# Relay product on GpSimd from weights in SBUF; low part of the key operand ahead of the scores, LSTM output's addition behind them

## What was changed

VectorE now writes the relay's normalised weights to a tile of their own in SBUF, `relay_weight`, and the three places' weights to PSUM as before. GpSimd multiplies the relay value by them (`weigh_relay`) into `mix[:, 3]`, ahead of its additions; VectorE's `weigh` does the three places only. The split of `xd` moves forward on both engines: on ScalarE ahead of the split of att and of h2, on VectorE ahead of the products. VectorE's `add_lstm` moves from ahead of the products to behind the split of att.

```diff
@@ -86,6 +86,7 @@
         top = sb("top", [2, HH])
         total = sb("total", [2, HH])
         scale = sb("scale", [2, HH])
+        relay_weight = sb("relay_weight", [2, HH])
 
 
         q_hi, q_lo = sb("q_hi", [3, KT, P], f32r), sb("q_lo", [3, KT, P], f32r)
@@ -143,8 +144,8 @@
         prod_done, summed = sem("prod_done"), sem("summed")
         topped, shifted, exp_done, totalled, inverted, weighed = (
             sem(n) for n in ("topped", "shifted", "exp_done", "totalled", "inverted", "weighed"))
-        mix_done, mix_pair, mix_pair2, att_done, att_turned = (
-            sem(n) for n in ("mix_done", "mix_pair", "mix_pair2", "att_done", "att_turned"))
+        mix_done, mix_pair, relay_mixed, mix_pair2, att_done, att_turned = (
+            sem(n) for n in ("mix_done", "mix_pair", "relay_mixed", "mix_pair2", "att_done", "att_turned"))
         att_hi_done, att_lo_done, o_mm = sem("att_hi_done"), sem("att_lo_done"), sem("o_mm")
         lstm_mm, gates_done, forgot, gained, cell_done, tanh_c, new_h_done, turned, h2_done = (
             sem(n) for n in ("lstm_mm", "gates_done", "forgot", "gained", "cell_done", "tanh_c", "new_h_done",
@@ -270,9 +271,20 @@
                 nc.gpsimd.tensor_tensor(q_lo[:, i % 3], X[:, :, pair_columns(i)], q_hi[:, i % 3].bitcast(f32),
                                         ALU.subtract).then_inc(q_lo_done, 1)
 
+            def weigh_relay(u):
+                i, h = divmod(u, 2)
+                if u == 0:
+                    pool.wait_ge(ad_done, 3)
+                pool.wait_ge(weighed, 2 * i + 1)
+                wait(pool, att_done, u)
+                w = relay_weight[:, h].unsqueeze(2).broadcast_to([P, HH, HEAD_DIM])
+                nc.gpsimd.tensor_tensor(by_head(mix[:, J:J + 1]), w, by_head(relay_d[:, h:h + 1]),
+                                        ALU.mult).then_inc(relay_mixed, 1)
+
             def add_places(u):
                 pool.wait_ge(mix_done, u + 1)
                 nc.gpsimd.tensor_tensor(mix[:, 0], mix[:, 0], mix[:, 1], ALU.add).then_inc(mix_pair, 1)
+                pool.wait_ge(relay_mixed, u + 1)
                 nc.gpsimd.tensor_tensor(mix[:, 2], mix[:, 2], mix[:, 3], ALU.add).then_inc(mix_pair2, 1)
                 wait(pool, att_turned, u - 1)
                 pool.wait_ge(mix_pair, u + 1)
@@ -299,6 +311,7 @@
                     less_condition(i)
                 u = step_of(slot, MIX)
                 if u is not None:
+                    weigh_relay(u)
                     add_places(u)
                 t = step_of(slot, FOLD)
                 if t is not None:
@@ -449,14 +462,15 @@
                 u = step_of(slot, KEYS)
                 if u is not None:
                     keep_keys(u)
+                i = pair_ended(slot)
+                if i is not None:
+                    split_xd(i)
                 u = step_of(slot, TURN)
                 if u is not None:
                     split_att(u)
                 if t is not None:
                     keep_h2(t)
-                i = pair_ended(slot)
                 if i is not None:
-                    split_xd(i)
                     split_q(i)
                 if slot == 1:
                     split_w(wq_hi[:], stage_q, ld_wq, wq_hi_done)
@@ -529,25 +543,23 @@
                 dve.wait_ge(totalled, i + 1)
                 nc.vector.reciprocal(scale[:], total[:]).then_inc(inverted, 1)
                 dve.wait_ge(inverted, i + 1)
-                alpha = ps_w[:, 0:2 * (J + 1) * HH].rearrange("p (s j h) -> p s j h", s=2, j=J + 1)
-                nc.vector.tensor_tensor(alpha, weight[:], scale[:].unsqueeze(2).broadcast_to([P, 2, J + 1, HH]),
+                wait(dve, relay_mixed, 2 * i)
+                nc.vector.tensor_tensor(relay_weight[:], weight[:, :, J], scale[:], ALU.mult).then_inc(weighed, 1)
+                alpha = ps_w[:, 0:2 * J * HH].rearrange("p (s j h) -> p s j h", s=2, j=J)
+                nc.vector.tensor_tensor(alpha, weight[:, :, 0:J], scale[:].unsqueeze(2).broadcast_to([P, 2, J, HH]),
                                         ALU.mult).then_inc(weighed, 1)
 
             def weigh(u):
                 i, h = divmod(u, 2)
-                dve.wait_ge(weighed, i + 1)
-                if u == 0:
-                    dve.wait_ge(ad_done, 3)
+                dve.wait_ge(weighed, 2 * i + 2)
                 wait(dve, att_done, u)
-                alpha = ps_w[:, h * (J + 1) * HH:(h + 1) * (J + 1) * HH]
+                alpha = ps_w[:, h * J * HH:(h + 1) * J * HH]
                 for j, n, a in places(i):
                     w = alpha[:, j * HH:(j + n) * HH]
-                    nc.vector.tensor_tensor(by_head(mix[:, j:j + n]),
-                                            w.unsqueeze(2).broadcast_to([P, n * HH, HEAD_DIM]),
-                                            by_head(key[:, h, a:a + n]), ALU.mult)
-                w = alpha[:, J * HH:(J + 1) * HH]
-                nc.vector.tensor_tensor(by_head(mix[:, J:J + 1]), w.unsqueeze(2).broadcast_to([P, HH, HEAD_DIM]),
-                                        by_head(relay_d[:, h:h + 1]), ALU.mult).then_inc(mix_done, 1)
+                    last = nc.vector.tensor_tensor(by_head(mix[:, j:j + n]),
+                                                   w.unsqueeze(2).broadcast_to([P, n * HH, HEAD_DIM]),
+                                                   by_head(key[:, h, a:a + n]), ALU.mult)
+                last.then_inc(mix_done, 1)
 
             def products(u):
                 i, h = divmod(u, 2)
@@ -619,8 +631,9 @@
                     if u % 2 == 0:
                         normalise(u // 2)
                     weigh(u)
-                if t is not None:
-                    add_lstm(t)
+                i = pair_ended(slot)
+                if i is not None:
+                    split_xd(i)
                 u = step_of(slot, SCORES)
                 if u is not None:
                     products(u)
@@ -630,9 +643,8 @@
                 u = step_of(slot, TURN)
                 if u is not None:
                     split_att(u)
-                i = pair_ended(slot)
-                if i is not None:
-                    split_xd(i)
+                if t is not None:
+                    add_lstm(t)
                 if slot == 1:
                     split_w(wq_lo[:], stage_q, wq_hi[:], wq_hi_done, wq_lo_done)
                 if slot == 3:
```

## What the kernel has to compute

```python
x = x + rnn(x, cond, L0)                 # h = tanh(h @ Wh + x @ Wx + b), 64 steps
# attention: 16 heads of 64, each place sees its neighbours and one relay row (from cond)
q, k = x @ WQ + bq, x @ WK + bk
ak, av = cond @ WK + bk, cond @ WV + bv
K = [ak, k[t-1], k[t], k[t+1]];  V = [av, k[t-1], k[t], k[t+1]]
x = x + (softmax(q . K / 8) @ V) @ WO + bo
x = x + lstm(x, cond, L2)                # 64 steps, gates of 4 * 256
x = x + rnn(x, cond, L3)                 # 64 steps
```

## Where the time went without the edit

| | |
|---|---|
| median of 3 runs | 818.2 us (816.8 to 818.42) |
| profiled execution: time / span | 817.38 / 815.6 us |
| TensorE busy (matmul) | 753.0 us, 92% |
| VectorE busy | 610.1 us, 75% |
| GpSimd busy | 349.4 us, 43% |
| ScalarE busy | 338.1 us, 41% |
| chain that ended last | TensorE 75%, VectorE 12%, issue 7%, ScalarE 4%, GpSimd 1% |
| granted TensorE clock | 0.989 of full speed |

### Its profile

One profiled execution on the slowest core, in us unless ns is written; L12 is line 12 of the kernel. 1 busy time (PEld: TensorE's weight loads), 2 busy tenths in 40 slices (PEclk: granted clock), 3 DMA queues, 4 the chain that ended last, 5 costly groups with the idle time before them and its releaser, 6 DMA issues.

```text
span 815.6 us, 12015 instructions
## 1 busy us (share of the span) xinstructions
PE 753.0 (92%) x4126; PEld 452.3 (55%) x4126; DVE 610.1 (75%) x955; ACT 338.1 (41%) x799; POOL 349.4 (43%) x388
## 2 busy tenths in 40 slices
PE   5798789999999999999999999999999999998986
PEld 2465565656464655556564656556564656554532
DVE  1258888888888887888888878888888877887221
ACT  3443334443444444444434444444444344433232
POOL 0105554454554455444545544554445554355100
PEclk9999999999999999999999999999999999999999
DMA  8612111001111011211111110111110111000000
GB/s 313 240 40 80 37 27 27 22 19 40 39 40 39 22 45 27 53 27 40 29 36 40 39 39 18 49 27 39 27 33 21 39 27 40 13 14 1 14 13 14
DMA packets 21036, 35.65 MB, mean 44 GB/s; under 512 B 3440, under 2 KB 10608, under 8 KB 20336
## 3 DMA queue, kind: packets, MB, share of 16 engines
q1 hardware_dynamic: 20976, 34.88, 15.6%
HBM read 13.89 MB, written 4.19 MB: 22 GB/s over the span
## 4 chain that ended last, share of the span: by engine, by line
PE 75%; DVE 12%; issue 7%; ACT 4%; POOL 1%; DMA 0%; SPq 0%; DVEq 0%; POOLq 0%; ACTq 0%
PE ps_lstm L698 14%; PE ps_lstm L705 10%; PE ps_rnn L668 7%; PE ps_rnn L675 5%; DVE prod L565 5%; PE ps_k L726 4%; PE ps_k L728 3%; PE ps_k L727 3%; PE ps_o L726 3%; PE ps_o L727 3%; PE ps_o L728 3%; PE ps_q L726 3%; PE ps_q L727 3%; PE ps_q L728 3%; PE ps_att L756 3%
## 5 line engine op out<-in xcount | busy, mean ns | idle before, releaser
L275 POOL TENSOR_TENSOR mix<-mix 128x512 f32<-128x512 f32 x64 | 81.6, 1276 | 222.3 <-DVE mix L549 222.3
L705 PE MATMUL ps_lstm<-lstm_wh,h 128*64 128x512 f32 x512 | 133.5, 594 | 0.0
L698 PE MATMUL ps_lstm<-lstm_wx,X 128*64 128x512 f32 x512 | 124.0, 604 | 6.2 <-ACT ps_lstm L342 6.1
L565 DVE TENSOR_TENSOR prod<-ps_q,key 128x1536 f32<-128x1536 f32 (+1 forms) x80 | 112.8, 1426 | 9.0 <-PE ps_q L728 9.0
L545 DVE TENSOR_TENSOR mix<-ps_w,key 128x1536 f32<-128x1536 f32 (+1 forms) x80 | 113.2, 1432 | 1.4 <-DVE ps_w L533 0.2
L572 DVE TENSOR_REDUCE score<-prod 128x24 f32<-128x1536 f32 x64 | 112.2, 1753 | 2.2
L319 ACT ACTIVATE rows<-ps_rnn 128x256 f32<-128x256 f32 (+1 forms) x80 | 30.4, 380 | 198.5 <-PE ps_rnn L675 198.5
L265 POOL TENSOR_TENSOR xd<-X,cond 128x256 f32<-128x256 f32 x32 | 26.2, 819 | 171.8 <-DVE X L517 171.8
L601 DVE TENSOR_TENSOR X<-X,h 128x128 f32<-128x128 f32 x64 | 41.2, 644 | 70.0 <-ACT h L367 70.0
L668 PE MATMUL ps_rnn<-rnn_w,X 128*64 128x256 f32 x512 | 88.1, 395 | 0.5 <-ACT ps_rnn L327 0.5
L280 POOL TENSOR_TENSOR att<-mix 128x512 f32<-128x512 f32 x64 | 82.0, 1282 | 10.8 <-POOL mix L276 10.5
(11 more groups left out here) (94 smaller groups left out, 1393.6 us busy)
## 6 DMA issues: line engine op xcount, KB each, us to landing
key<-key SPq DMA_DIRECT2D x128, 128.0 KB, 2.3
out<-X SPq DMA_DIRECT2D x16, 256.0 KB, 2.5
X<-x_in SPq DMA_DIRECT2D x8, 256.0 KB, 3.1
rnn_w<-rnn_in SPq DMA_DIRECT2D x2, 512.0 KB, 8.6
key<-wk_in SPq DMA_DIRECT2D x1, 1024.0 KB, 8.0
key<-wq_in SPq DMA_DIRECT2D x1, 1024.0 KB, 11.1
mix<-wv_in SPq DMA_DIRECT2D x1, 1024.0 KB, 13.0
X<-wo_in SPq DMA_DIRECT2D x1, 1024.0 KB, 14.9
```

Source lines behind the costliest of these rows:

```text
L565: last = nc.vector.tensor_tensor(prod[:, j:j + n], ps_q[:].unsqueeze(1).broadcast_to([P, n, HALF]), key[:, h, a:a + n], ALU.mult)
L698: nc.tensor.matmul(ps_lstm[half * N:(half + 1) * N], X[:, k, columns(t)], lstm_wx[:, k, half], start=False, stop=False, skip_group_check=True)
L705: last = nc.tensor.matmul(ps_lstm[half * N:(half + 1) * N], h2[:, k], lstm_wh[:, k, half], start=False, stop=(k == KT - 1), skip_group_che ...
```

## Timing with the edit

Change in run time: -4.8%.

The changed kernel takes 778.56 us, median of 4 runs (778.05 to 780.53), against 818.31 us (816.8 to 818.57) for the kernel before on the same chip: ratio 0.9522, 95% interval 0.9502 to 0.9543. That is 39.8 us less, where 23 to 24 us had been forecast. The profiled execution took 780.53 us, with a span of 778.7 us. It was the longest of the four, at a mean granted clock of 0.995 where the others had 0.997 to 0.999; in part for this the two traces show a difference of 36.9 us between their spans and not 39.8 us.

A forecast was written before the change was run, and what follows sets the result against it. TensorE was taken to bound the steady part, busy 43.28 of 44.9 us in four slots. About 15 waits of 1.63 us, 24 us, less small new waits, gave 817.4 - 23 = 794.5 us, range 789 to 806.

The forecast's parts named there:

- the wait for xd_lo: Steady part, TensorE's first key projection of every fourth slot: waits 1.62 us through order alone; forecast to go whole.
- 15 waits of 1.63 us: TensorE's waits for xd_lo, forecast to go: about 24 us, less a little for small new waits.
- this sum: Whole run: about 15 waits of 1.63 us, 24 us, less small new waits: 817.4 - 23 = 794.5 us.
- the rest: Waits for xd_lo outside 150 to 750 us, part of the page's 27.8 us: not counted, may be start-up.
- the forecast's own row: Profile row for TensorE's waits for xd_lo between 150 and 750 us: 12 times, 19.5 us.
- The way to slower: GpSimd's broadcast product takes 6 us, not 1.28; GpSimd bounds at 46 us, run near 836 us; slower: chance 0.04.

## Afterwards

### Why the prediction was right in kind and wrong in size

The main cause is the place of xd_lo in VectorE's and ScalarE's order. It was made behind the products, their sum and the split of att, and TensorE's key projection stood waiting for it. With nothing changed but the place of this split the kernel took 781.84 us against 818.01 us, 36.2 us less, where the whole change gives 39.8 us. (The split moved on both engines there; the two were not tried apart.) That part of the forecast was right: TensorE bounds the steady part, the wait for xd_lo was its only gap (13 waits, 19.8 us), and it went whole. After the change a stretch of 42.70 us over four slots holds 42.70 us of matmuls.

The size was forecast as 15 waits of 1.63 us, 24 us, less a little for new waits, so 794.5 us; 778.56 us came, a gain of 39.8 us. The step that failed is this sum: it took the waits of the steady part, at the idle time in their rows, for the whole gain. Three things were wrong in it:

- The start-up was left out. The page gave 27.8 us of waiting for xd_lo in the whole run, of which 19.5 us lay between 150 and 750 us; the forecast put the rest at nothing, since it may be start-up. It was start-up, six waits with 8.3 us in sum (the last of them, 0.3 us, just behind it), and it could be gained all the same: the start-up, the first 16 of the pipeline's slots, went from 130.91 to 120.19 us. With the whole change but the split put back the kernel took 788.5 us, and the start-up 128.73 us, so 8.5 of the 10.7 us hang on the split. This is the larger part of the miss.
- The clock was left out. At the end of four of the waits, two in the start-up and two in the steady part, TensorE's granted clock fell to 0.50 (1.2 GHz) for 3 to 4 us. The two steady slots concerned took 12.82 and 12.84 us where their neighbours took 11.2, so each stretch cost 1.6 us. When the waits went, the stretches went. With the split put back, four waits came back in the start-up (6.0 us in sum), and a half-clock stretch with each of the two long ones.
- The price of one wait was a little low. The idle time in the row, 1.62 us, counts from the modelled end of TensorE's transposes. From the start of the transposes to the start of the key projection it was 2.05 us before (436.16 to 438.21) and 0.20 us after (413.28 to 413.48): 1.85 us for each. The steady slots with a wait and without a half-clock stretch took 11.2 to 11.3 us against 9.3 us after the change, which gives 1.9 us. Against that the count of 15 was high: the forecast's own row has 12 waits in the steady part, and the slots show 12 late ones and one small excess of 0.6 us.

So the steady part gave 26.7 us and the start-up 10.7 us that the sum lacked; the tail gave back 0.75 us, to a half-clock stretch of the profiled execution. That the 24 us of the sum lie near the 26.7 us is in part luck: three waits too many (4.9 us) stand against a price too low by some 0.27 us in 12 slots and two stretches of 1.6 us left out. These 36.6 us are those of the profiled executions; the 39.8 us are those of the medians, and differ because the profiled execution of the changed kernel was 2.0 us above its median and that of the kernel before 0.9 us under its own.

The forecast also said that GpSimd would carry the relay product unseen, and that it would cost 1.28 us. It cost 1.05 us; in four slots GpSimd's busy time rose by 3.9 us (21.87 to 25.73), where 5.1 us had been forecast. The way to slower, 6 us for a product with a broadcast operand, did not come about.

What the forecast did not see, though its sum doesn't hang on it, is that the parts overlap. Alone, the split gained 36.2 us, the later LSTM addition 19.3 us and the relay product on GpSimd 12.4 us, 67.9 us together; the whole gained 39.8 us. In the steady part of the profiled executions, where none of these four kernels has a half-clock stretch, it is 26.5, 20.7 and 9.6 us, 56.8 us together, against 26.7 us. All three bring the same xd_lo forward, and once TensorE no longer waits for it there is no more to gain from it in the steady part: with the split put back and the two others kept, the steady part still took 535.80 us. What the two others add to the split is 3.3 us (781.84 against 778.56 us), and 2.3 us of this is in the start-up. That fits VectorE's timeline of the changed kernel, which is busy for 30.3 of the 31 us from 65 to 96 us, so that each relay product of 0.68 us counts there.

### What to carry to other kernels

Where a small product is made late only because of the engine's order and another engine waits for it, move the small one first and see whether the rest of the change still has anything to gain: parts that relieve the same wait don't add up. Take the gain from the start-up too, stage by stage, since the same wait may stand there with another length, and look at the granted clock behind each wait. Here a row's idle time (1.62 us) was less than what the wait cost; the distance between starts in a disturbed and an undisturbed slot (1.85 to 1.9 us) is the price to take.

### What the runs showed of the hardware

Not every wait lowered the clock. Of 13 steady waits for xd_lo of at most 1.70 us in the kernel before, two (1.69 and 1.70 us) were followed by a half-clock stretch, and three others of 1.69 us were not. What tells them apart was not tried, and stays open.

A small VectorE operation with both inputs in SBUF takes as long as the GpSimd operation that it starts inside. In the changed kernel's timeline:

```profile
414.57 1.09 POOL L281 TENSOR_TENSOR mix<-relay_weight,relay_d 128x512 f32<-128x512 f32 x1
...
414.68 1.13 DVE L516 SCALAR_TENSOR_TENSOR gates<-gates 128x128 f32<-128x128 f32 x1
```

This operation of the LSTM cell takes 0.28 us when GpSimd is idle, and 1.13 us here; it ends 0.15 us after GpSimd's. In the steady part of the changed kernel all 24 of the cell's operations that start inside a GpSimd operation end 0.14 to 0.16 us behind it; the 24 that start 0.03 to 0.04 us ahead of one take 0.29 us as if it weren't there. The three-place product, which reads its weights from PSUM, took 1.76 us beside the relay product as it had before without it. The Trainium skill says in "SBUF — State Buffer", "SBUF: two separate sides", that a VectorE operation with two SBUF inputs and a GpSimd operation that reads SBUF share a port pair as an exclusive lock, held for the whole instruction; the trace agrees, by these numbers. The changed kernel pays this on the LSTM cell, where VectorE has time: it waits there for the gates for 117.3 us in the run.
